# Biases of the slice-attention FFN carried by a constant feature, slice tokens head by head, a compact key side

### Which function is being tuned?

```python
def layernorm(x):
    m, v = mean(x), var(x)                       # over the 256 features
    return (x - m) / sqrt(v + 1e-5)

h = patches @ W.T + b
h = h + knn_attention(layernorm(h), Wqkv, Wout, bout)
h = h + ffn(layernorm(h), ...)

def ffn(x, W_fx, b_fx, W_x, b_x, W_slice, b_slice, W_q, W_k, W_v, W_out, b_out, temperature):
    fx_mid = (x @ W_fx + b_fx)                   # per head: tokens x 64
    x_mid = (x @ W_x + b_x)
    slice_weights = softmax((x_mid @ W_slice + b_slice) / clip(temperature, 0.1, 5.0))   # over 64 slices
    slice_norm = slice_weights.sum(tokens)
    slice_token = einsum('bhnc,bhng->bhgc', fx_mid, slice_weights) / (slice_norm + 1e-5)
    q, k, v = slice_token @ W_q, slice_token @ W_k, slice_token @ W_v
    attn = softmax(q @ k.T * SCALE)              # 64 x 64 per head
    out_slice = attn @ v
    out_x = einsum('bhgc,bhng->bhnc', out_slice, slice_weights)
    return out_x @ W_out + b_out
```

### What was edited?

Three things.

1. The biases. A normalised row sums to zero over its 256 features, so feature 0 equals minus the sum of the others. The weight row of feature 0 can therefore be subtracted from all other rows, and feature 0 is free to be a constant 1 that multiplies a row holding the bias. ScalarE writes the 1 into column 0 of the turned input, GpSimd and VectorE rework the weights at setup (one more constant is loaded: row 0 of W_fx, broadcast to 128 partitions), and the product of a ones tile with the bias rows at the end of each logit and value tile goes, with the setup of those rows.
2. The slice tokens. Before, two heads shared a product of 128 weights columns and 129 columns, of which the two diagonal blocks were used. Now each head has a product with 64 weight columns and 65 columns, into its own half of the partitions.
3. The key side. The folded W_q W_k product is applied to the compact 256 columns of the slice tokens, and not to the block-diagonal 512; the compact tokens are copied out of PSUM first.

```diff
@@ -322,15 +321,14 @@
         token_values = flat[:, 0:PAIRS * E].rearrange("p (c e) -> p c e", c=PAIRS)
         flat = swT[:, :, :, :].rearrange("p a b c -> p (a b c)").bitcast(fp32)
         wlog_f = flat[:, 0:1024].rearrange("p (c n) -> p c n", c=EC)
-        bxrep = flat[:, 1024:1536].rearrange("p (c k) -> p c k", c=PAIRS)
         flat = sw_hl[:, :, :, :].rearrange("p a b c -> p (a b c)").bitcast(fp32)
-        bslice_s, bfx_s, blog_s = [flat[:, n * 512:(n + 1) * 512] for n in range(3)]
+        bslice_s, bfx_s, wfx0_s = [flat[:, n * 512:(n + 1) * 512] for n in range(3)]
         wslice_s, wqT2_s, wkT2_s, wvT2_s = [flat[:, 1536 + n * P:1536 + (n + 1) * P] for n in range(4)]
         wtok_f = [x[:, :, :].rearrange("p a b -> p (a b)").bitcast(fp32)[:, 0:KT // THIRDS * E]
                   .rearrange("p (k e) -> p k e", k=KT // THIRDS) for x in (v_h, v_l)]
         wtok_f.append(hX[1][:, 0:KT // THIRDS, :])
         qkv_consts = [(wqk_f, wqkv[:, :, 0:2 * INNER]), (wv_f, wqkv[:, :, 2 * INNER:])] + qkv_consts
-        consts += [(wfx_f, wfx), (wxT_s, wxT), (wout_f[:], wout), (bslice_s, bslice), (bfx_s, bfx), (wout2_s, wout2),
+        consts += [(wfx_f, wfx), (wxT_s, wxT), (wout_f[:], wout), (bslice_s, bslice), (bfx_s, bfx), (wfx0_s, wfx[0:1, 0, :].to_broadcast([P, INNER])), (wout2_s, wout2),
                    (wslice_s, wslice), (wqT2_s, wqT2), (wkT2_s, wkT2), (wvT2_s, wvT2)]
 
 
...
@@ -717,10 +715,7 @@
                     bank_ = empty(front, "wlog", 0, c)
                     for p in C4:
                         mm(bank_[:, p * P:(p + 1) * P], wxT_s[:, p, c * P:(c + 1) * P], wslice_s, start=True, stop=True)
-                bank_ = empty(front, "blog", 0, 0)
-                for p in C4:
-                    mm(bank_[:, p * P:(p + 1) * P], bxrep[:, p, :], wslice_s, start=True, stop=True)
-                mm(empty(front, "wqk", 0, 0)[:, 0:P], wqT2_s, wkT2_s, start=True, stop=True)
+                mm(empty(front, "wqk", 0, 0)[:, 0:P], wkT2_s, wqT2_s, start=True, stop=True)
                 for g in range(2):
                     bank_ = empty(front, "wvo", 0, g)
                     for p in (2 * g, 2 * g + 1):
...
@@ -966,40 +961,37 @@
                 bank_ = empty(rest, which, i, t)
                 h_, l_ = z2T_of[i]
                 if t == NT - 1:
-                    folded(bank_, (h_, l_), (halves(w_h), halves(w_l)), ends=False)
-                    for r, half in zip(FOLDS, HALVES):
-                        mm(bank_[r, 0:INNER // 2], ones[:, 0:HALF], bias_rows[:, half], start=False, stop=True)\
-                            .then_inc(rest.full_of(which), 1)
+                    for last in folded(bank_, (h_, l_), (halves(w_h), halves(w_l)), ends=True):
+                        last.then_inc(rest.full_of(which), 1)
                     return
                 rows = cols_of(t)
                 for c in range(EC):
-                    split_product(bank_[:, :], (h_[:, c, rows], l_[:, c, rows]),
-                                  (w_h[:, c, :], w_l[:, c, :]), first=(c == 0), last=False)
-                mm(bank_[:, :], ones[:], bias_rows[:], start=False, stop=True).then_inc(rest.full_of(which), 2)
+                    last = split_product(bank_[:, :], (h_[:, c, rows], l_[:, c, rows]),
+                                         (w_h[:, c, :], w_l[:, c, :]), first=(c == 0), last=(c == EC - 1))
+                last.then_inc(rest.full_of(which), 2)
 
             def logits(i, t):
-                ffn_in(i, "logit", wlog_h, wlog_l, ones_log, t)
+                ffn_in(i, "logit", wlog_h, wlog_l, t)
 
             def fxs(i, t):
-                ffn_in(i, "fx", wfx_h, wfx_l, ones_fx, t)
+                ffn_in(i, "fx", wfx_h, wfx_l, t)
 
             def tokens(i, t):
                 pe.wait_ge(*split_done(i, t))
                 pe.wait_ge(*rest.gone("fx", i, t))
                 banks_ = [empty(rest, "token", i, g) if t == 0 else rest.bank("token", i, g) for g in range(2)]
-                if t < NT - 1:
-                    for p in C4:
-                        dst = banks_[p // 2][:, p % 2 * (P + 1):(p % 2 + 1) * (P + 1)]
-                        h_, l_ = [sw_hl[:, t, x, p * P:(p + 1) * P] for x in range(2)]
-                        split_product(dst, (h_, l_), (fx_h[:, t, p, :], fx_l[:, t, p, :]), first=(t == 0 and p % 2 == 0), last=False)
-                    return
-                for j in range(2):
-                    dst = slice(j * (P + 1), (j + 1) * (P + 1))
-                    for n, (x, f) in enumerate(((0, fx_h), (1, fx_h), (0, fx_l))):
-                        for r, to in zip(FOLDS, banks_):
-                            last = mm(to[:, dst], sw3_hl[r, x, j * P:(j + 1) * P], f[r, NT - 1, j, :], start=False,
-                                      stop=(j == 1 and n == 2))
-                            if j == 1 and n == 2:
+                terms = ((0, fx_h), (0, fx_l), (1, fx_h))
+                for c in C4 if t < NT - 1 else range(PAIRS // 2):
+                    dst = slice(c % 2 * (DH + 1), (c % 2 + 1) * (DH + 1))
+                    for n, (x, f) in enumerate(terms):
+                        for r, to in ((slice(0, P), banks_[c // 2]),) if t < NT - 1 else zip(FOLDS, banks_):
+                            for j, own in enumerate(FOLDS):
+                                h = 2 * c + j
+                                w = sw_hl[:, t, x, :] if t < NT - 1 else sw3_hl[r, x, :]
+                                done = t == NT - 1 and c == 1 and n == 2
+                                last = mm(to[own, dst], w[:, h * DH:(h + 1) * DH], f[r, t, h, :],
+                                          start=(t == 0 and c % 2 == 0 and n == 0), stop=done)
+                            if done:
                                 last.then_inc(rest.full_of("token"), 1)
 
             def square_tr(i, src, kind):
...
@@ -1013,16 +1005,16 @@
                 square_tr(i, token, "tokenT")
 
             def token_q(i):
-                pe.wait_ge(tokenT_whole, i + 1)
+                pe.wait_ge(tokenC_whole, i + 1)
                 bank_ = empty(rest, "tokenQ", i, 0)
-                mm(bank_[:, :], wqk_s[:], tokenT[:, :, :], start=True, stop=True).then_inc(rest.full_of("tokenQ"), 1)
+                mm(bank_[:, 0:PAIRS * SLICES], wqk_s[:], tokenC[:, :, :], start=True, stop=True).then_inc(rest.full_of("tokenQ"), 1)
 
             def token_scores(i):
                 pe.wait_ge(*rest.gone("tokenT", i, 0))
                 pe.wait_ge(*rest.gone("tokenQ", i, 0))
                 bank_ = empty(rest, "s2", i, 0)
                 for p in C4:
-                    last = mm(bank_[:, p * SLICES:(p + 1) * SLICES], tokenQ[:, p, :], tokenC[:, p, :],
+                    last = mm(bank_[:, p * SLICES:(p + 1) * SLICES], tokenT[:, p, :], tokenK[:, p, :],
                               start=True, stop=True)
                 last.then_inc(rest.full_of("s2"), 1)
 
...
@@ -1409,6 +1401,8 @@
             def setup_rest(n):
                 act.wait_ge(consts_in, 16 * len(consts))
                 w, w_f = ((wout_h, wout_f[:]), (wfx_h, wfx_f))[n]
+                if n == 1:
+                    act.wait_ge(fx_step, 2)
                 A_(w[:], w_f, ACT.Copy).then_inc(weights_high, 1)
 
             def setup_products_out():
...
@@ -1538,8 +1532,9 @@
                 if g == 0 and i > 0:
                     act.wait_ge(*(front.holds("zT", i, 1) if i == LAST else rest.holds("z2T", i - 1, 1)))
                     take_wait()
+                A_(z2f_of[i][:, 2 * g:2 * g + 2, 0], width_s[:, 0:2], ACT.Exp, scale=0.0)
                 for t in (2 * g, 2 * g + 1):
-                    A_(z2f_of[i][:, t, :], h2_of[i][:, t, :], ACT.Identity, scale=rstd2[:, t:t + 1], bias=nb2[:, t:t + 1])\
+                    A_(z2f_of[i][:, t, 1:E], h2_of[i][:, t, 1:E], ACT.Identity, scale=rstd2[:, t:t + 1], bias=nb2[:, t:t + 1])\
                         .then_inc(z2_full, 1)
 
             def high_z2(i, g):
...
@@ -1578,19 +1573,19 @@
                     act.wait_ge(*rest.holds("token", i - 1, 1))
                 take_wait()
                 n = PAIRS if t < NT - 1 else PAIRS // 2
-                A_(fx_h[:, t, 0:n, 0:P], rest.bank("fx", i, t)[:, 0:n * P].rearrange("p (c k) -> p c k", c=n),
+                A_(fx_h[:, t, 0:2 * n, 0:DH], rest.bank("fx", i, t)[:, 0:n * P].rearrange("p (h k) -> p h k", h=2 * n),
                    ACT.Copy).then_inc(fx_high, 1)
 
             def token_cols(i):
                 act.wait_ge(*rest.holds("tokenT", i, 0))
                 bank_ = by_pairs(rest.bank("tokenT", i, 0)[:, :])
-                A_(tokenT[:, :, :], bank_, ACT.Copy).then_inc(tokenT_whole, 1)
                 A_(tokenC[0:DH, :, :], bank_[0:DH, :, 0:SLICES], ACT.Copy)
-                A_(tokenC[DH:P, :, :], bank_[DH:P, :, SLICES:P], ACT.Copy).then_inc(rest.free_of("tokenT"), 1)
+                A_(tokenC[DH:P, :, :], bank_[DH:P, :, SLICES:P], ACT.Copy).then_inc(tokenC_whole, 1)
```

(78 more changed lines are left out.)

7 lines of the change are left out of this document (1 added, 6 removed).

### Where does the old version spend its time?

The page is one execution under the profiler, slowest core; times in us unless marked ns, Lnnn a source line. Parts: engine busy times, 40 slices in busy tenths (PEclk is TensorE's granted clock), DMA queues, the critical chain, the costliest instruction groups (busy, mean ns, idle before and its releaser), DMA issues.

```text
span 370.2 us, 9438 instructions; the slowest of 8 cores (363.6 to 370.2 us)
## 1 busy us (share of the span) xinstructions
PE 341.7 (92%) x3063; PEld 216.4 (58%) x3063; DVE 303.1 (82%) x852; ACT 284.4 (77%) x634; POOL 259.8 (70%) x342
## 2 busy tenths in 40 slices
PE   8869996998779999998999999999999999899885
PEld 3646763443435774654678675556675576577654
DVE  1479999889986889998997888999989987766643
ACT  4464489989879898899778988998889999534340
POOL 5776699777766988798385988798679999622000
PEclk9989999999969999999999999999999999999999
DMA  7995107989944689385577426968488779800331
GB/s 186 259 314 162 44 4 142 166 120 140 124 96 89 124 126 143 69 149 91 113 137 135 86 42 65 150 102 147 108 161 124 114 129 161 126 2 2 60 90 49
DMA packets 136671, 43.02 MB, mean 116 GB/s; under 512 B 122956, under 2 KB 134960, under 8 KB 136624
## 3 DMA queue, kind: packets, MB, share of 16 engines
q1 hardware_dynamic: 136192, 41.64, 62.5%
q10 hardware_dynamic: 432, 0.79, 0.8%
HBM read 11.25 MB, written 1.81 MB: 35 GB/s over the span
## 4 chain that ended last, share of the span: by engine, by line
PE 51%; DMA 11%; SPq 8%; DVE 8%; ACT 8%; POOL 7%; issue 6%; DVEq 0%; ACTq 0%; POOLq 0%
DMA probsT<-parts 9%; PE bank L700 8%; PE bank L702 7%; PE bank L701 7%; PE bank L757 5%; POOL parts L2902 5%; PE bank L931 4%; PE bank L866 4%; SPq L490 3%; DMA bout_s<-bout 3%; ACT probs L1507 2%; PE bank L1061 2%; ACT parts L1525 2%; PE bank L935 2%; PE bank L768 2%
## 5 line engine op out<-in xcount | busy, mean ns | idle before, releaser
L2902 POOL TENSOR_TENSOR parts<-probs,parts 128x441 f16<-128x441 f32 x112 | 113.0, 1035 | 29.0 <-ACT parts L1525 18.6
L1507 ACT ACTIVATE probs<-probs,nmx 128x441 f32<-128x441 f32 x112 | 72.8, 653 | 3.7 <-DVE nmx L2136 3.5
L2136 DVE CUSTOM_DVE_ANT_0 probs<-bank,mask 128x441 f32<-128x441 f32 x112 | 63.9, 611 | 4.9 <-POOL parts L2902 3.5
L1525 ACT ACTIVATE parts<-probs 128x441 f16<-128x441 f32 x112 | 57.4, 565 | 4.2 <-DMA probsT<-parts 2.3
L2890 POOL TENSOR_SCALAR probs<-probs,rec 128x441 f32<-128x441 f32 x56 | 35.7, 640 | 11.2 <-DVE rec L2144 11.0
L2103 DVE MAX8 top<-score 128x8 f32<-128x441 f32 x64 | 37.9, 608 | 0.7
L2105 DVE MATCH_REPLACE8 score<-top,score 128x441 f32<-128x441 f32 x64 | 38.4, 602 | 0.0
L1515 ACT ACTIVATE probs<-probs,rec 128x441 f32<-128x441 f32 x56 | 36.5, 655 | 1.4 <-DVE rec L2144 1.3
L757 PE MATMUL bank<-wtok_h,patches_h 128*128 128x256 f16 (+1 forms) x120 | 26.3, 274 | 1.8 <-POOL patches_l L2842 1.3
L757 PE MATMUL bank<-wtok_h,patches_l 128*128 128x256 f16 (+1 forms) x120 | 26.2, 272 | 0.0
L757 PE MATMUL bank<-wtok_l,patches_h 128*128 128x256 f16 (+1 forms) x120 | 26.2, 272 | 0.0
(11 more groups left out here) (313 smaller groups left out, 1123.6 us busy)
## 6 DMA issues: line engine op xcount, KB each, us to landing
patches<-xt SPq DMA_DIRECT2D x10, 384.0 KB, 5.6
probsT<-parts SPq DMA_TRANSPOSE x112, 3.1
out<-h SPq DMA_DIRECT2D x3, 384.0 KB
probsT<-wqkv SPq DMA_DIRECT2D x1, 1024.0 KB, 7.8
patches<-xt SPq DMA_DIRECT2D x3, 192.0 KB, 3.8
probsT<-wqkv SPq DMA_DIRECT2D x1, 512.0 KB, 8.8
probsT<-wfx SPq DMA_DIRECT2D x1, 512.0 KB, 8.3
probsT<-wxT SPq DMA_DIRECT2D x1, 512.0 KB, 9.4
```

Source lines behind the costliest of these rows:

```text
L1507: A_(probs[probs_place(i, s)][:, j, :], probs[probs_place(i, s)][:, j, :], ACT.Exp, scale=-1.0, bias=nmx[:, n:n + 1], accum_out=den[:, n:n ...
L1525: A_(parts[s % 2][:, 0, j * NP:j * NP + TOKENS], probs[probs_place(i, s)][:, j, :], ACT.Copy).then_inc(part_high, 1)
L2136: V.tensor_tensor_reduce(out=probs[probs_place(i, s)][:, j, :], in0=front.bank("XY"[j], i, s)[:, 0:TOKENS], in1=mask[i % 2][:, t, 0:TOKENS ...
L2902: G_.tensor_tensor(parts[s % 2][:, 1, own], probs[probs_place(i, s)][:, j, :], parts[s % 2][:, 0, own], ALU.subtract)\
```

### How fast was the old version?

| what | value |
|---|---|
| times measured | 370.15, 372.4 and 385.61 us, median 372.4 us |
| the profiled execution's own time | 372.12 us |
| its span (slowest core; the others 363.6 to 369.8) | 370.2 us |
| PE busy | 341.7 us (92%), 3063 products |
| DVE, ACT, POOL busy | 303.1 us (82%), 284.4 us (77%), 259.8 us (70%) |
| granted TensorE clock by core | 0.985 to 0.993 |
| chain that ended last, by engine | PE 51%, DMA 11%, SPq 8%, DVE 8%, ACT 8%, POOL 7%, issue 6% |
| key-side product, 128x512 f32 (L1018) | 8 passes in four images, 4.2 us busy, mean 601 ns |

### Faster or slower?

Change in run time: +1.6%.

The kernel got slower: the ratio of its time to the time before is 1.0165 [1.0099, 1.0231], where 5 us of gain (a ratio of 0.987) were predicted. The ratio is taken from executions of 375.40 and 378.44 us, against 370.15 and 372.4 us before.

A forecast was written before the change was run, and what follows sets the result against it. TensorE was taken to bound about half of the kernel (51% of the chain). Of some 12 us removed, 7 us on the chain less 1 us setup, 0.5 us ScalarE writes and 0.5 us queues gave 5 us: 367.5 us, range 362.5 to 372.5.

The forecast's parts named there:

- TensorE bounds about half, and 7 us of the removed work lie on the chain: Whole kernel: TensorE has 51% of the chain; of some 12 us removed, 7 us count, mainly image 1 and the ending.
- The durations of the removed products: TensorE's FFN: 0.22 us per 512-column bias product, 0.033 us per narrow pair; with key side and setup some 12 us.
- the 6.1 us of the sum: TensorE's bias products: 5.2 us for 24 of 512 columns and 0.9 us for eight half-width pairs.
- 3 us were counted for the ending: Ending, from about 330 us: about 3 us of the removed TensorE work lies on the chain there.
- The setup costs 1 us: Setup: its product waits for GpSimd's reworked weights, ScalarE for the second subtraction; 1 us added.
- Other queues' limits cost 0.5 us: On the chain: limits of other queues take back 0.5 us of the gain.
- The strongest way to the other side: Setup: ScalarE's wait starts the pipeline 4 us later, the FFN's gain stays hidden behind the softmax, which ends at 375 us.

### Why was the prediction wrong?

The prediction was 367.5 us, 5 us faster; the kernel got 1.65% slower [0.99%, 2.31%].

**The main cause is the place of TensorE's code loads.** TensorE's program comes in loads of 16 KB, 25 in an execution of the kernel before and 26 or 27 in one of the kernel after, which run among the kernel's own transfers. The narrow token pairs made the program longer (3207 products where there were 3063), so the loads come at other points of the work. The attention softmax makes 112 exponentials on ScalarE, which pace the kernel. In the stretch from exponential 92 to 96 a load now falls among the DMAs that transpose the probabilities: the transpose beside it lands 5.03 us after its issue where the same one lands after 2.95 us without the collision, GpSimd waits 1.23 us for it, and the stretch takes 6.3 us and not 5.4 us.

The proof is the complete, changed kernel with nothing but its warm-up products exchanged, so that TensorE's program is 96 instructions longer ahead of all work. Its ratio to before is 0.9921 [0.9884, 0.9958] and not 1.0165, it takes 370.85 us where the changed kernel had 375.40 and 378.44 us, and its median core's span is 366.0 us and not 369.5, which is 3.5 us. The exchange alters the warm-up too, but not for a quicker start: the first exponential came 1.2 us later. In seven kernels (before, after and five variants) it was seen ahead of this test that the stretch takes 5.4 us where the load comes 5 to 6.5 us after exponential 84, and 6.3 or 6.4 us where it comes 10.7 to 11.6 us after it; in the two kernels that were lengthened it came at 6.0 to 7.1 us, and they took 5.4 us. The Trainium skill ("Advanced Engine Details and Errata", ISA Cache) gives a line of this cache as 16 KB or 256 instructions; as an estimate from it, 3207 products with 3207 weight loads fill 25.1 such lines. The trace agrees, since the page of the profile counts 26 loads (the first line is the kernel's own transfers; packets, MB, share):

```profile
q1 hardware_dynamic: 136336, 41.91, 61.2%
...
q8 instruction: 26, 0.43, 0.5%
```

The Trainium skill also says ("DMA: Bandwidth & Descriptors", Issuing engines are not separate DMA queues) that transfers started by ScalarE, SyncE or GpSimd run on the same 16 DMA engines and interleave. The traces show that a code load meets them too: for 1.3 us at the load's end and behind it the transfers of after ran at 16 GB/s, with two transposes issued and not landed, where the lengthened kernel moved 149 GB/s.

Step by step:

- *TensorE bounds about half, and 7 us of the removed work lie on the chain.* The mechanism was right, the size too large. With the bias products alone left out of the kernel before, the ratio is 0.9896 [0.9845, 0.9947], that is 4 us. With the whole change but without its rework of the weights at setup, and with the loads out of the way, the median core is 4.5 us shorter (362.6 against 367.1 us). About 1 us of either is a collision that the kernel before has itself, from exponential 52 to 56 (13.6 us where 12.6 are had without), so 3 to 4 us belong to the work.
- *The durations of the removed products.* They hold where they were measured. The bias products left out of before took its busy time from 340.1 to 333.3 us, 6.8 us for the 6.1 us of the sum. A narrow pair starts every 0.03 us. The stretch from the last tokens to the end fell from 20.0 to 19.0 us, but all that comes behind the last exponential only from 56.6 to 56.0 us with the loads out of the way (55.5 us without the rework too), where 3 us were counted for the ending.
- *The setup costs 1 us.* This term was mis-sized. It costs 3.1 us: the first exponential starts at 52.0 us and not at 48.9. The broadcast row makes the constants land about 2 us later, the two subtractions and a copy add 4.85 us to GpSimd, and ScalarE stands 4.25 us behind them with the patches after it. With the broadcast row alone left out the first exponential came at 49.5 to 51.0 us. Taking all of the rework out of the lengthened kernel moved its ratio from 0.9921 to 0.982, which is 1.0%, and its median core from 366.0 to 362.6 us.
- *Other queues' limits cost 0.5 us.* This is the step that failed. The term held nothing for transfers that move against each other. What moved was a transfer that no line of the kernel issues, and on the median core it cost 3.5 us.
- *The strongest way to the other side* had the setup's wait start the pipeline 4 us late, with 375 us at the end. The delay came almost as told (3.1 us). That the time did too is a coincidence: with the delay removed the kernel still took 1.0111 [1.0049, 1.0173] of the time before. It also had the FFN's gain hidden behind the softmax, and the gain shows as soon as the loads are moved.

The sum for the median core: 4.5 us of gain (the change without rework and with the loads out of the way), 3.4 us for the rework in the setup, 3.5 us for the place of the loads, so 2.4 us slower, which is what the spans say (369.5 against 367.1 us). On this core the loads and the setup cost about the same. Of the 3.5 us, three stretches of the softmax and the tokens behind it show 2.6 us (from 52 to 56, from 92 to 96 and behind exponential 111); only in the second of them was the late transpose itself followed.

What stays open is the rest up to the measured 6 us, which comes from the slowest core, since it sets the time. In the timed executions of after the slowest core stood 3.5 and 7 us above the median core, in the profiled one of before 3.2 us. A part of that may be the clock. With less work TensorE idles longer behind the softmax, and its granted clock falls to 0.5 for 3.4 us: at some time past 150 us, the kernel's end left aside, in none of the cores of before and in 5 of 8 after. On core 7 of after (the second window holds a fall; window, its length, then busy us and instructions of PE, of its weight loads, of DVE, ACT and POOL, granted clock, DMA share, GB/s):

```profile
310.00:317.00 7.00, 5.64 (x29) 2.91 (x28) 4.44 (x10) 5.35 (x14) 4.12 (x5) 1.00 0.82 117
317.00:323.00 6.00, 5.13 (x94) 4.95 (x96) 4.39 (x9) 1.16 (x3) 4.33 (x3) 0.72 0.71 136
```

Core 2 of before, in the same two windows, was busy 6.78 us in the first and kept its full clock in both:

```profile
310.00:317.00 7.00, 6.78 (x55) 3.97 (x53) 3.81 (x14) 6.63 (x16) 5.61 (x7) 1.00 0.96 161
```

The Trainium skill ("TensorE: Matmul & The Clock Gate", Part 1) has idle time lower this clock, and the trace agrees. Products that fill three idle places brought the changed kernel without its rework of the weights from 1.0111 to 1.0011, but they moved code loads as well, so that isn't all the clock's for certain. The lengthened complete kernel has such a fall on 6 of 8 cores, no fewer than after, and is faster than after by 6 us, so the clock isn't the main cause.

The size of the lengthening's effect is known less well than its direction. The kernel before took 371.3 us beside the changed kernel (the mean of 370.15 and 372.4), but 373.96 us on the chip of the lengthened one. Of the 2.4% between the two ratios, 1.6% is in the changed kernels' own times (376.9 and 370.85 us) and the rest in that yardstick. On two other chips before took 370.24 and 370.97 us, so that the lengthened kernel beats before is shown for its own chip alone. Why a load of 1.22 us makes a transpose land 2.1 us later isn't shown; the DMA engines were mostly idle in between.

### What carries over to other kernels?

Before a change of some 1% is judged, compare the code loads of the busiest engine (the DMA kind "instruction") in both traces: one that moves among DMAs on the chain was worth about 1 us here, good or bad, and 96 instructions put ahead of all work were enough to move it away. A change that turns one product into two narrow ones is cheap in array time and not in program length. And in a setup whose constants gate the first stage, every wait of an engine in program order is passed on to all that stands behind it: count the whole queue behind the wait, not the wait's own operation.

### What did the runs show of the hardware?

- Code loads of 16 KB, 25 to 27 in an execution, take 0.9 to 2.7 us each, and a transposing DMA beside one lands about 2 us later (2.95 us from its issue became 5.03 us). Ninety-six instructions at the start of TensorE's program were worth 1.6% of the kernel's time (376.9 to 370.85 us) and, without the rework of the setup, 1.5% (372.98 to 367.4 us).
- At the end of such a load and behind it the core's DMA engines moved 16 GB/s for 1.3 us with transposes outstanding, where they moved 149 GB/s without it.
- One constant of one row, broadcast to 128 partitions (256 KB written), delayed the landing of the constants behind it by about 2 us.
- Pairs of products with 64 weight columns in opposite halves of the array start 0.03 us apart, where one full product of 129 columns takes 0.057 us.
- With less work TensorE got falls of its clock that it didn't have before (none of 8 cores past 150 us, then 5 of 8): each is 3.4 us at 0.5.
